# The residual stage of a two-layer graph network: row and attention added by VectorE instead of by TensorE

## Chip, cores and metric

The kernel runs on one core of a Trainium2 chip. The metric is the device time of the whole kernel in microseconds (us), with the inputs and weights in the chip's memory at the start and the result there at the end.

## What is computed

Fifty thousand nodes with 128 features each pass through two graph layers. The stage that the change touches is the end of the first layer's attention: the sum of messages of a node, divided by the sum of its scores, is added to the node's row, and the result goes through a batch norm.

```python
score = K_h[src] * Q_h[dst] / np.sqrt(DH) * E_e
score = jnp.exp(jnp.clip(score.sum(-1, keepdims=True), -5.0, 5.0))
msg = V_h[src] * score
wV = jax.ops.segment_sum(msg, dst, num_segments=N)
Z = jax.ops.segment_sum(score, dst, num_segments=N)
h_attn = (wV / (Z + 1e-06)).reshape(N, D)
h = x + h_attn
h = _batchnorm(h, bn1_g, bn1_b)
h2 = jax.nn.relu(h @ W1 + b1)
h2 = h2 @ W2 + b2
h = h + h2
h = _batchnorm(h, bn2_g, bn2_b)
```

Here x is the normalized and rectified row, which an earlier stage has written to memory as `h_nodes`; H is 8 heads of DH 16 features. The in-degree of each node, which the second layer needs, is counted beside the sums.

## The kernel before

The kernel is a chain of stages with a barrier of all engines between them: `prepare_stage`, `edge_stages`, `residual_stage`, `mlp_stage`, `normed_stage`, `convolution_stage` and `output_stage`. The program is written engine by engine, with semaphores by hand. Inside a stage nothing schedules the work but the order in which each engine's block is written.

**The table.** The edge stages leave one row of 144 numbers for each node in `table`: 128 sums of messages, 8 sums of scores (column `WCOL`) and the count of edges (column `CCOL`).

**Steps.** `residual_stage` goes through the nodes in 98 steps, `NG` = 97 of 512 nodes (128 partitions by 4 nodes) and a last one of 336. The helper `walk` (line 120) writes out each engine's loop: it takes a list of pairs of a lag and a function, and in iteration u it calls each function for step u minus its lag, in the order of the list. Each buffer in on-chip memory (SBUF) is a ring of `RING` = 6 slots; each output of TensorE goes to one of two banks of its output memory (PSUM) in turn. The first `KEPT` = 42 steps leave their result on chip in `resident`; the other 56 write it to memory as `h1T` (a transposed form, features on partitions) and the next stage reads it again.

**One step before**, by engine:
- SyncE (`load`, lines 1186 to 1197): loads the rows `b_h` (256 KB) once TensorE has turned the step six before, and the table's rows `b_acc` (288 KB) once attention of the step six before is done. `store` (line 1199), with a lag of 5, writes `b_h1T` (256 KB) in the steps that are not kept. It stands in the same queue as the loads.
- VectorE: `weights` adds 1e-6 to the 32 sums of scores (line 1233), copies the 4 counts into `in_deg` (line 1235) and takes 32 reciprocals (line 1237); `measure`, with a lag of 3, takes the statistics for the batch norm (line 1245).
- GpSimd: `residual` multiplies the 512 sums of messages of each partition by the reciprocals into `b_attn` (line 1217).
- TensorE: `turn` makes 8 matmuls against the identity, which transpose and add at once: for each of the 4 nodes of a partition, the row starts a sum (line 1279) and attention completes it (line 1280) in the same bank. Each such matmul on 32-bit numbers has two records in the profile, so a step has 16.
- ScalarE: `evacuate` copies the bank (128 x 512) to `resident` or `b_h1T` (line 1263).

Of the kernel before, what the change touches and what calls it, by code (L numbers as in the profile page):

```python
# [1155 lines left out]
def residual_stage(nc, k):  # L1156

    ctx = Stage(nc)
    with ctx:
# [8 lines left out]
        h = sb("h", [P, R, 4, D])  # L1168
        weight = sb("weight", [P, R, 4, H])
        weight_inv = sb("weight_inv", [P, R, 4, H])  # L1170
        attn = sb("attn", [P, R, 4, D])
        h1T = sb("h1T", [P, R, 512])
# [6 lines left out]
        turned, h1T_ready, h1T_measured = sem("turned"), sem("h1T_ready"), sem("h1T_measured")  # L1179
        held, act_held = sem("held"), sem("act_held")  # L1180
        banks = k["bank"][0:2]

        with nc.Block() as block:
            @block.sync
            def _(sp):
                def load(s):
                    free = s.ago(R)
                    if s.had(R):

                        sp.wait_ge(turned, free)  # L1190
# [35 lines left out]
            def _(dve):  # L1226
                def weights(s):
                    r, n = s.rows, s.tiles
                    full, free = s.landed(), s.ago(R)
                    dve.wait_ge(acc_landed[s.slot], full)  # L1230
                    if s.had(R):
                        dve.wait_ge(attn_ready, free)
                    dve.tensor_scalar(weight[0:r, s.slot, 0:n, :], acc[0:r, s.slot, 0:n, WCOL:WCOL + H],
                                      1e-6, None, ALU.add).then_inc(weight_ready, 1)
                    dve.tensor_copy(cols(k["in_deg"], s, 4), acc[0:r, s.slot, 0:n, CCOL]).then_inc(counts_ready, 1)
                    dve.wait_ge(weight_ready, s.done)
                    dve.reciprocal(weight_inv[0:r, s.slot, 0:n, :], weight[0:r, s.slot, 0:n, :])\
                        .then_inc(inv_ready, 1)

# [7 lines left out]
                walk(dve, NG, R, [(0, weights), (3, measure)], NODE_SIZES, KEPT)  # L1247

            @block.scalar
            def _(act):  # L1250
                def evacuate(s):
                    act.wait_ge(turned, s.done)
                    if s.kept:
                        act.sem_inc(act_held, 1)
                        to = resident_cols(k, s)
                    else:
                        to = h1T[:, s.slot, 0:s.width]
                    if s.had_moved:

                        stored, free = s.moved_before(), s.ago(R)  # L1260
                        act.wait_ge(h1T_stored[s.slot], stored)
                        act.wait_ge(h1T_measured, free)
                    act.activation(to, banks[s.bank][:, 0:s.width], ACT.Copy).then_inc(h1T_ready, 1)

                walk(act, NG, R, [(0, evacuate)], NODE_SIZES, KEPT)

            @block.tensor
            def _(pe):
                def turn(s):
                    r = s.rows  # L1270
                    full, free = s.landed(), s.ago(2)
                    pe.wait_ge(h_landed[s.slot], full)
                    pe.wait_ge(attn_ready, s.done)
                    if s.had(2):

                        pe.wait_ge(h1T_ready, free)
                    for j in range(s.tiles):
                        to = banks[s.bank][:, j * r:(j + 1) * r]
                        pe.matmul(to, h[0:r, s.slot, j, :], k["ident"][0:r, 0:r], start=True, stop=False)
                        last = pe.matmul(to, attn[0:r, s.slot, j, :], k["ident"][0:r, 0:r], start=False,  # L1280
                                         stop=True)
                    last.then_inc(turned, 1)

                walk(pe, NG, R, [(0, turn)], NODE_SIZES)
# [672 lines left out]
```

## Time and profile before

| | |
|---|---|
| Median of 3 runs | 3592.93 us (3592.79 to 3594.76) |
| Time of the profiled execution | 3589.25 us |
| Its span | 3587.5 us |
| Granted clock of TensorE, mean of the span | 0.858 |
| Residual stage, first load issued to last store issued | 1915.8 to 2114.2 us |
| TensorE (matmul) busy, whole span | 2506.2 us, 70% |
| VectorE busy | 2456.0 us, 68% |
| ScalarE busy | 1881.1 us, 52% |
| GpSimd busy | 2382.3 us, 66% |

The span is what the profile shows of one execution, and the device time of that same execution is 1.75 us longer; the median of the unprofiled runs is 3.7 us above it. The engines' names in the rows are PE (TensorE matmul), PEld (TensorE weight load), DVE (VectorE), ACT (ScalarE), POOL (GpSimd) and SP (SyncE). Names with b_ belong to the residual stage, d_ to the normed stage and f_ to the output stage; `bank` is PSUM.

### The profile page before, as it was taken

To read this page: it belongs to the slowest core of one execution; us is meant where nothing else is said; L and a number is where in the kernel's file an instruction comes from. 1 tells how busy PE (TensorE), PEld (TensorE's weight loads), DVE (VectorE), ACT (ScalarE), POOL (GpSimd) and SP (SyncE) were. 2 spreads that over 40 slices of the span, in tenths; PEclk is the share of its full clock that TensorE was granted. 3 is DMA by queue.
4 is the path that set the end of the run, shared out by engine and by line. 5 is a ranking of instruction groups with operands and counts; after the bars stand their busy time and mean duration, and the time that the engine had idled before them with its cause. 6 is when DMAs were issued, how large, how long until landed. Compare 5 with 4: busy or idle time off the path is not lost. (4 is left out here: it accounts for less than half of the span.)

```text
span 3587.5 us, 66537 instructions
## 1 busy us (share of the span) xinstructions
PE 2506.2 (70%) x14109; PEld 1930.6 (54%) x14109; DVE 2456.0 (68%) x9937; ACT 1881.1 (52%) x5510; POOL 2382.3 (66%) x2165
## 2 busy tenths in 40 slices
PE   4566666666666666666666989996334777887898
PEld 3455544545554554454456964443222665777888
DVE  9666666666666666666665656666886445567998
ACT  0455555555555555555552334445996012446887
POOL 0577777777777777777774557775731777774343
PEclk9888888888888888888887999997555799999999
DMA  8244444444444444444446950344697223344576
GB/s 334 71 90 90 90 87 86 89 89 90 90 91 88 89 90 89 90 90 87 88 86 204 367 207 1 109 154 147 200 372 261 65 83 104 124 139 144 174 251 222
DMA packets 316343, 486.40 MB, mean 136 GB/s; under 512 B 61963, under 2 KB 138923, under 8 KB 312727
## 3 DMA queue, kind: packets, MB, share of 16 engines
q1 hardware_dynamic: 193364, 350.90, 28.9%
q0 software_dynamic: 106336, 106.13, 16.5%
q10 hardware_dynamic: 16354, 26.27, 2.0%
q8 instruction: 92, 1.51, 0.2%
q14 instruction: 197, 1.61, 0.1%
HBM read 278.83 MB, written 204.24 MB: 135 GB/s over the span
## 5 line engine op out<-in xcount | busy, mean ns | idle before, releaser
L694 POOL DMA_INDIRECT rows_in<-in_x_dram,ends x782 | 768.6, 983 | 345.8 <-issue 237.2
L700 POOL DMA_INDIRECT table<-group,target x391 | 631.5, 1615 | 156.0 <-issue 119.2
L1761 PE MATMUL bank<-e_g,e_hot 128*128 x2344 | 395.0, 318 | 124.1 <-DVE e_hot L1722 109.6
L1632 POOL DMA_INDIRECT order<-pair,order_at x391 | 375.7, 961 | 154.7 <-issue 130.6
L1702 POOL DMA_INDIRECT e_g<-g,e_order x391 | 374.6, 958 | 122.0 <-issue 106.4
L1761 PEld LDWEIGHTS bank<-e_g,e_hot 128*128 128x128 f32 x2344 | 334.2, 209 | 185.0 <-issue 165.5
L1722 DVE TENSOR_SCALAR e_hot<-e_wide,e_key,block_base 128x256 f32<-128x256 f32 x586 | 258.7, 443 | 244.1 <-SPq L1685 96.2
L956 ACT ACTIVATE h<-rows_in,negmean 128x128 f32<-128x128 f32 (+1 forms) x782 | 249.8, 390 | 288.7 <-DVE negmean L747 285.2
L1080 PE MATMUL bank<-message,same 128*128 128x144 f32 (+1 forms) x782 | 190.6, 380 | 239.4 <-issue 119.7
L1063 PE MATMUL bank<-Wkv,hT 128*128 128x256 f32 (+1 forms) x782 | 293.3, 461 | 77.3 <-ACT hT L983 77.3
L1099 PE MATMUL bank<-base_high,ident_h 128*128 128x196 f16 x391 | 114.7, 293 | 318.1 <-DVE chosen L839 311.6
L763 DVE TENSOR_TENSOR same<-bank,dst_f 128x256 f32<-128x256 f32 x196 | 83.0, 424 | 353.0 <-PE bank L1043 327.2
L1080 PEld LDWEIGHTS bank<-message,same 128*128 128x128 f32 (+1 forms) x782 | 141.9, 245 | 283.9 <-issue 143.4
L736 DVE BATCH_NORM_STATS2 stat<-rows_in 128x6 f32<-128x128 f32 (+1 forms) x782 | 170.1, 280 | 160.8 <-DMA rows_in<-in_x_dram,ends 159.9
L1099 PEld LDWEIGHTS bank<-base_high,ident_h 128*128 128x128 f16 x391 | 43.2, 110 | 409.6 <-DVE chosen L839 380.3
L1831 POOL TENSOR_TENSOR f_total<-f_hs,f_h 128x512 f32<-128x512 f32 x98 | 124.9, 1274 | 200.9 <-DVE f_hs L1875 200.9
L1739 ACT ACTIVATE e_acc<-bank 128x256 f32<-128x256 f32 x196 | 75.2, 384 | 348.5 <-PE bank L1761 345.1
L1621 PE MATMUL bank<-ident,d_zn 128*128 128x128 f32 x392 | 108.8, 434 | 175.5 <-ACT d_zn L1534 175.2
L1063 PEld LDWEIGHTS bank<-Wkv,hT 128*128 128x128 f32 (+1 forms) x782 | 137.6, 221 | 136.2 <-ACT hT L983 136.2
L1421 PE MATMUL bank<-c_y,W 128*128 128x512 f32 x392 | 186.4, 599 | 8.4 <-ACT c_y L1368 8.4
L1621 PEld LDWEIGHTS bank<-ident,d_zn 128*128 128x128 f32 x392 | 70.1, 216 | 214.3 <-ACT d_zn L1534 148.9
L948 ACT ACTIVATE q<-bank 128x256 f32<-128x256 f32 x196 | 75.2, 384 | 209.1 <-PE bank L1067 209.1
(229 smaller groups left out, 7535.9 us busy)
## 6 DMA issues: line engine op xcount, KB each, us to landing
table<-a_zeros SPq DMA_DIRECT2D x26, 1084.5 KB
b_acc<-table SPq DMA_DIRECT2D x97, 288.0 KB
attr<-in_edge_attr_dram SPq DMA_DIRECT2D x195, 128.0 KB, 2.1
xn<-in_x_dram SPq DMA_DIRECT2D x97, 256.0 KB
h_nodes<-hn SPq DMA_DIRECT2D x97, 256.0 KB
b_h<-h_nodes SPq DMA_DIRECT2D x97, 256.0 KB
d_xg<-in_x_dram SPq DMA_DIRECT2D x97, 256.0 KB
g<-d_g SPq DMA_DIRECT2D x97, 256.0 KB, 3.9
```

Source lines behind the costliest of these rows:

```text
L694: pool.indirect_dma_start(rows_in[0:s.rows, s.slot, j, end, :], None, x, bass.IndirectOffsetOnAxis(ends[0:s.rows, 2 * s.index + j, end:end ...
L700: pool.indirect_dma_start(table, bass.IndirectOffsetOnAxis(target[0:s.rows, 2 * s.index + j:2 * s.index + j + 1], 0), group[0:s.rows, s.sl ...
L736: last = dve.bn_stats(stat[0:s.rows, s.slot, a, :], rows_in[0:s.rows, s.slot, a // 2, a % 2, :])
L956: last = act.activation(h[0:r, s.slot, a, :], rows_in[0:r, s.slot, a // 2, a % 2, :], ACT.Relu, bias=negmean[0:r, s.slot, a:a + 1])
L1063: pe.matmul(kv[s.slot][0:r, j, :, :].rearrange("p a f -> p (a f)"), hT[:, s.slot, 2 * j, 0:r], k["Wkv"][:, :], start=True, stop=True)
L1080: last = pe.matmul(grp[0:r, j, :], same[0:r, s.slot, j, 0:r], message[0:r, s.slot, j, :], start=True, stop=True)
L1421: last = pe.matmul(up[s.bank][c][:, 0:w], k["W1"][:, c * D:(c + 1) * D], y[:, s.slot, 0:w], start=True, stop=True)
L1621: last = pe.transpose(banks[s.bank][0:r, j * D:(j + 1) * D], zn[:, s.slot, j * r:(j + 1) * r], k["ident"][:, :])
L1632: pool.indirect_dma_start(k["order"], bass.IndirectOffsetOnAxis(k["order_at"][0:r, t:t + 1], 0), k["pair"][0:r, t, :], None).then_inc(stor ...
L1702: pool.indirect_dma_start(g[0:r, t % GR, :], None, k["g"], bass.IndirectOffsetOnAxis(order[0:r, t, 0:1], 0)).then_inc(landed[t % GR], 16)
L1722: dve.tensor_scalar(hot[:, i % HR, :], wide[:, :], key[:, bass.ds(tile, 1)], k["block_base"][:, i:i + 1], ALU.subtract, ALU.is_equal)\
L1761: last = pe.matmul(spans[:, bass.ds(bank + 4 * c, 4), :].rearrange("p a n -> p (a n)"), hot[:, i % HR, c * P:(c + 1) * P], rows, start=Fal ...
```

## The change

The transposition no longer adds. TensorE turns the row and attention separately, into two banks each (`bank_h`, banks 0 and 1; `bank_attn`, banks 2 and 3), with `transpose`, which is one record of the profile per node of a partition. ScalarE copies the turned row from its bank to a new ring `hT`, and VectorE adds the turned attention from its bank to `hT` on the way into `resident` or `b_h1T`. ScalarE takes over the addition of 1e-6 (now an activation with a bias from a new tile `small`) and the copy of the counts. The load of rows waits for the turned row alone.

```diff
@@ -1187,7 +1191,7 @@
                     if s.had(R):
 
-                        sp.wait_ge(turned, free)
+                        sp.wait_ge(h_turned, free)
                     sp.dma_start(h[0:s.rows, s.slot, 0:s.tiles, :], node_rows(k["h"], s))\
                         .then_inc(h_landed[s.slot], 16)
...
@@ -1224,18 +1228,26 @@
             @block.vector
             def _(dve):
-                def weights(s):
+                def invert(s):
                     r, n = s.rows, s.tiles
-                    full, free = s.landed(), s.ago(R)
-                    dve.wait_ge(acc_landed[s.slot], full)
+                    dve.wait_ge(weight_ready, s.done)
                     if s.had(R):
-                        dve.wait_ge(attn_ready, free)
-                    dve.tensor_scalar(weight[0:r, s.slot, 0:n, :], acc[0:r, s.slot, 0:n, WCOL:WCOL + H],
-                                      1e-6, None, ALU.add).then_inc(weight_ready, 1)
-                    dve.tensor_copy(cols(k["in_deg"], s, 4), acc[0:r, s.slot, 0:n, CCOL]).then_inc(counts_ready, 1)
-                    dve.wait_ge(weight_ready, s.done)
+                        dve.wait_ge(attn_ready, s.ago(R))
                     dve.reciprocal(weight_inv[0:r, s.slot, 0:n, :], weight[0:r, s.slot, 0:n, :])\
                         .then_inc(inv_ready, 1)
+
+                def add(s):
+                    w = s.width
+                    dve.wait_ge(turned, s.done)
+                    dve.wait_ge(hT_ready, s.done)
+                    if s.had_moved:
+
+                        dve.wait_ge(h1T_stored[s.slot], s.moved_before())
+                    if s.kept:
+                        dve.sem_inc(held, 1)
+                    to = resident_cols(k, s) if s.kept else h1T[:, s.slot, 0:w]
+                    dve.tensor_tensor(to[:, 0:w], bank_attn[s.bank][:, 0:w], hT[:, s.slot, 0:w], ALU.add)\
+                        .then_inc(h1T_ready, 1)
...
-                walk(dve, NG, R, [(0, weights), (3, measure)], NODE_SIZES, KEPT)
+                dve.memset(small[:, :], 1e-6).then_inc(small_ready, 1)
+                walk(dve, NG, R, [(0, invert), (2, add), (3, measure)], NODE_SIZES, KEPT)
 
             @block.scalar
             def _(act):
+                def weights(s):
+                    r, n = s.rows, s.tiles
+                    full, free = s.landed(), s.ago(R)
+                    act.wait_ge(acc_landed[s.slot], full)
+                    if s.had(R):
+                        act.wait_ge(inv_ready, free)
+                    act.activation(weight[0:r, s.slot, 0:n, :], acc[0:r, s.slot, 0:n, WCOL:WCOL + H], ACT.Identity,
+                                   bias=small[0:r, :]).then_inc(weight_ready, 1)
+                    act.activation(cols(k["in_deg"], s, 4), acc[0:r, s.slot, 0:n, CCOL], ACT.Copy)\
+                        .then_inc(counts_ready, 1)
+
                 def evacuate(s):
...
-                    act.activation(to, banks[s.bank][:, 0:s.width], ACT.Copy).then_inc(h1T_ready, 1)
-
-                walk(act, NG, R, [(0, evacuate)], NODE_SIZES, KEPT)
+                    act.wait_ge(h_turned, s.done)
+                    if s.had(R):
+                        act.wait_ge(h1T_ready, s.ago(R))
+                    act.activation(hT[:, s.slot, 0:s.width], bank_h[s.bank][:, 0:s.width], ACT.Copy)\
+                        .then_inc(hT_ready, 1)
+
+                act.wait_ge(small_ready, 1)
+                walk(act, NG, R, [(0, weights), (1, evacuate)], NODE_SIZES)
 
             @block.tensor
             def _(pe):
-                def turn(s):
+                def turn_h(s):
                     r = s.rows
-                    full, free = s.landed(), s.ago(2)
-                    pe.wait_ge(h_landed[s.slot], full)
+                    pe.wait_ge(h_landed[s.slot], s.landed())
+                    if s.had(2):
+
+                        pe.wait_ge(hT_ready, s.ago(2))
+                    for j in range(s.tiles):
+                        last = pe.transpose(bank_h[s.bank][:, j * r:(j + 1) * r], h[0:r, s.slot, j, :],
+                                            k["ident"][0:r, 0:r])
+                    last.then_inc(h_turned, 1)
+
+                def turn_attn(s):
+                    r = s.rows
                     pe.wait_ge(attn_ready, s.done)
                     if s.had(2):
 
-                        pe.wait_ge(h1T_ready, free)
+                        pe.wait_ge(h1T_ready, s.ago(2))
                     for j in range(s.tiles):
-                        to = banks[s.bank][:, j * r:(j + 1) * r]
-                        pe.matmul(to, h[0:r, s.slot, j, :], k["ident"][0:r, 0:r], start=True, stop=False)
-                        last = pe.matmul(to, attn[0:r, s.slot, j, :], k["ident"][0:r, 0:r], start=False,
-                                         stop=True)
+                        last = pe.transpose(bank_attn[s.bank][:, j * r:(j + 1) * r], attn[0:r, s.slot, j, :],
+                                            k["ident"][0:r, 0:r])
                     last.then_inc(turned, 1)
 
-                walk(pe, NG, R, [(0, turn)], NODE_SIZES)
+                walk(pe, NG, R, [(0, turn_h), (0, turn_attn)], NODE_SIZES)
```

What this does to the order on VectorE, in the loop over the kept steps, is seen first in the kernel before: one step of that engine (ISA rows change a semaphore or wait, REGISTER_ALU rows work out a semaphore's value).

```order
L1233 TENSOR_SCALAR b_weight<-b_acc 128x32
L1235 ISA
L1235 COPY in_deg<-b_acc 128x4
L1236 REGISTER_ALU
L1237 RECIPROCAL b_weight_inv<-b_weight 128x32
L1245 ISA
L1245 BN_STATS bn<-resident 128x6
```

And the same place after the change, one step of VectorE:

```order
L1233 REGISTER_ALU
L1236 RECIPROCAL b_weight_inv<-b_weight 128x32
L1249 ISA
L1249 TENSOR_TENSOR resident<-bank,b_hT 128x512
L1257 ISA
L1257 BN_STATS bn<-resident 128x6
```

Two small operations of VectorE have left the step and one over 512 numbers of each partition stands between the reciprocal and the statistics: it belongs to the step two before that of the reciprocal.

On ScalarE, one step of the same loop before the change was a copy of the bank alone (line 1263). After the change it is this, where the copy belongs to the step before that of the small operations:

```order
L1269 REGISTER_ALU
L1270 ACTIVATE b_weight<-b_acc,b_small 128x32
L1272 ISA
L1272 ACTIVATE in_deg<-b_acc 128x4
L1279 ACTIVATE b_hT<-bank 128x512
```

On TensorE the alternation of lines 1279 and 1280, eight matmuls for a step, has become four transposes of the row and four of attention.

## Rows read from the trace of the kernel before

**Rows 1.** Windows of two stretches: busy us (instructions) by engine, clock, DMA share, GB/s
```profile
1930.00:1950.00 20.00, 20.00 (x182) 20.00 (x180) 13.52 (x45) 6.57 (x11) 11.63 (x12) 1.00 0.93 304
...
2030.00:2050.00 20.00, 19.39 (x157) 17.85 (x155) 11.92 (x40) 5.73 (x10) 10.13 (x10) 1.00 1.05 406
```

**Rows 2.** Groups of instructions, whole span: busy us, mean ns, idle before and its releaser
```profile
L1279 PE MATMUL bank<-ident,b_h 128*128 128x128 f32 (+1 forms) x784 | 157.9, 283 | 21.1 <-POOL b_attn L1217 20.6
...
L1217 POOL TENSOR_TENSOR b_attn<-b_acc,b_weight_inv 128x512 f32<-128x512 f32 x98 | 103.8, 1059 | 101.1 <-DVE b_weight_inv L1237 101.1
```

**Rows 3.** Waits, 1916 to 2003 us, then 2003 to 2114 us: total us, times, longest
```profile
DVE b_weight L1233 <- DMA b_acc<-table: 13.4, 6, 8.9
...
DVE b_weight L1233 <- DMA b_acc<-table: 45.6, 50, 2.0
```

**Rows 4.** Timeline of VectorE, steps kept on chip: start us, us, engine, line, operation
```profile
1958.80 0.69 DVE L1245 BATCH_NORM_STATS2 bn<-resident  x1 [0.65 <-ACT resident L1263]
1959.41 0.16 DVE L1233 TENSOR_SCALAR b_weight<-b_acc 128x32 f32<-128x32 f32 x1
```

**Rows 5.** Register operations of the statistics line: count, ns min/median/max
```profile
L1245 DVEq FUSED_REGOPS  x72: 57/75/111, 1937.1 to 2108.1; - x72
```

**Rows 6.** Timeline of VectorE, later steps of the same stage
```profile
2007.36 0.35 DVE L1237 RECIPROCAL b_weight_inv<-b_weight 128x32 f32<-128x32 f32 x1
2007.63 0.63 DVE L1245 BATCH_NORM_STATS2 bn<-b_h1T 128x6 f32<-128x512 f32 x1
```

**Rows 7.** Timeline of VectorE, then of GpSimd, in the output stage
```profile
3279.41 0.69 DVE L1893 TENSOR_TENSOR f_res<-bank,resident 128x512 f32<-128x512 f32 x1 [1.80 <-PE bank L1928]
3280.01 0.68 DVE L1875 TENSOR_TENSOR f_hs<-f_total,in_deg 128x512 f32<-128x512 f32 x1
3280.80 1.79 DVE L1881 TENSOR_TENSOR f_times<-f_hs,f_h 128x512 f32<-128x512 f32 x1
...
3280.77 1.27 POOL L1831 TENSOR_TENSOR f_total<-f_hs,f_h 128x512 f32<-128x512 f32 x1 [3.72 <-DVE f_hs L1875]
```

**Rows 8.** Timeline at the stage's start (VectorE, ScalarE) and at step 41
```profile
1923.27 0.30 DVE L1233 TENSOR_SCALAR b_weight<-b_acc 128x32 f32<-128x32 f32 x1 [0.88 <-DMA b_acc<-table]
...
1924.76 0.37 DVE L1233 TENSOR_SCALAR b_weight<-b_acc 128x32 f32<-128x32 f32 x1 [0.81 <-DMA b_acc<-table]
...
1927.39 0.60 ACT L1263 ACTIVATE resident<-bank 128x512 f32<-128x512 f32 x1 [1.81 <-PE bank L1280]
...
1998.93 0.60 ACT L1263 ACTIVATE resident<-bank 128x512 f32 x1 [1.19 <-PE bank L1280]
```

**Rows 9.** Timeline of TensorE, start of the output stage
```profile
3272.67 1.11 PE L1912 MATMUL bank<-ident,f_times 128*128 128x128 f32 x4 [9.20 <-DVE f_times L1881]
...
3276.07 1.06 PE L1912 MATMUL bank<-ident,f_total 128*128 128x128 f32 x4
3276.93 0.64 PE L1926 MATMUL bank<-Ws,f_bothT 128*128 128x128 f32 x2
...
3279.09 0.60 PE L1912 MATMUL bank<-ident,f_times 128*128 128x128 f32 x4
3279.53 0.60 PE L1912 MATMUL bank<-ident,f_total 128*128 128x128 f32 x4
```

**Rows 10.** Windows of the same start, then of the normed stage (columns as in rows 1)
```profile
3276.00:3278.00 2.00, 2.00 (x13) 2.00 (x12) 1.60 (x1) 2.00 (x6) 1.06 (x1) 0.57 0.00 0
3278.00:3280.00 2.00, 2.00 (x21) 2.00 (x20) 0.59 (x1) 1.78 (x5) 0.00 (x0) 1.00 0.04 8
...
2500.00:2520.00 20.00, 7.80 (x28) 5.01 (x28) 16.32 (x88) 19.09 (x49) 15.33 (x16) 0.50 0.60 185
```

**Rows 11.** Timeline of the stage's last step, GpSimd and VectorE
```profile
2109.98 1.06 POOL L1217 TENSOR_TENSOR b_attn<-b_acc,b_weight_inv 84x512 f32<-84x512 f32 x1 [0.49 <-DVE b_weight_inv L1237]
...
2113.86 0.51 DVE L1245 BATCH_NORM_STATS2 bn<-b_h1T 128x6 f32<-128x336 f32 x1 [0.64 <-ACT b_h1T L1263]
```

**Rows 12.** A small step of ScalarE in an edge stage (columns as in rows 2)
```profile
L969 ACT ACTIVATE message<-clipped 128x16 f32<-128x16 f32 x196 | 42.3, 216 | 219.8 <-DVE clipped L796 218.6 <-issue 1.1
```

More of the change, by code:

```diff
@@ L1168, in residual_stage @@
         h = sb("h", [P, R, 4, D])
+        small = sb("small", [P, 1])
+        small_ready = sem("small_ready")
         weight = sb("weight", [P, R, 4, H])
@@ L1171, in residual_stage @@
         attn = sb("attn", [P, R, 4, D])
+        hT = sb("hT", [P, R, 512])
         h1T = sb("h1T", [P, R, 512])
@@ L1178, in residual_stage @@
         counts_ready = sem("counts_ready")
-        turned, h1T_ready, h1T_measured = sem("turned"), sem("h1T_ready"), sem("h1T_measured")
-        held, act_held = sem("held"), sem("act_held")
-        banks = k["bank"][0:2]
+        turned, h_turned, hT_ready = sem("turned"), sem("h_turned"), sem("hT_ready")
+        h1T_ready, h1T_measured = sem("h1T_ready"), sem("h1T_measured")
+        held = sem("held")
+        bank_h, bank_attn = k["bank"][0:2], k["bank"][2:4]
         with nc.Block() as block:
@@ L1245, in measure @@
                     dve.bn_stats(stat_cols(k["bn1"], s), of).then_inc(h1T_measured, 1)
-                walk(dve, NG, R, [(0, weights), (3, measure)], NODE_SIZES, KEPT)
+                dve.memset(small[:, :], 1e-6).then_inc(small_ready, 1)
+                walk(dve, NG, R, [(0, invert), (2, add), (3, measure)], NODE_SIZES, KEPT)
             @block.scalar
             def _(act):
-                def evacuate(s):
[L1252 to L1262, printed above, removed]
-                    act.activation(to, banks[s.bank][:, 0:s.width], ACT.Copy).then_inc(h1T_ready, 1)
```

## The prediction

> **What bounds the kernel now.** The stages are parted by barriers, so the change is worth what it does inside the residual stage, some 198 us of 3587.5. I read first the windows of that stage [rows 1]. It has two halves. In the steps that are kept on chip TensorE is busy for all of the 20 us at the full granted clock (1.00, its level of 2.4 GHz), while VectorE has a third of its time free, ScalarE two thirds, and the transfers run at 304 GB/s. In the later steps, which also store 256 KB each, the transfers run at 406 GB/s and TensorE has small gaps.
>
> Then the starts of ScalarE's copies [rows 8]: step 1 at 1927.39, step 41 at 1998.93, so 71.54 us for 40 steps, **1.79 us a step**. Matmuls of line 1279 are 784 in all, 8 a step [rows 2], and line 1280 has as many; 16 records in 1.79 us are 0.112 us each. TensorE sets the pace here. The waits say the same: VectorE waited for a load of the table 6 times in the first half, and 50 times in the second [rows 3]. For the second half the bytes give the pace: 288 + 256 + 256 KB are 819,200 bytes, at 406 GB/s **2.02 us a step**. That half is bound by transfers, which the change neither adds to nor takes from.
>
> So the first half can gain, down to whatever is next, and the second half can't gain but can lose.
>
> **TensorE's part.** The change turns 16 records of a step into 8 transposes. At the full clock four of them start within 0.44 us (3279.09 to 3279.53) [rows 9], so eight take 0.88 us. TensorE would be free for half of its time.
>
> **VectorE's part: the next bound.** What counts is the time from one start to the next. A reciprocal takes 0.27 us of that (2007.36 to 2007.63) [rows 6], the statistics 0.61 us (1958.80 to 1959.41) [rows 4]. The new addition is seen nowhere in this stage; the nearest row is the output stage's sum of a bank and an on-chip tensor of the same shape, 0.60 us (3279.41 to 3280.01) [rows 7]. That is 1.48 us. The semaphores' values cost register operations of 75 ns [rows 5]; if one a step isn't hidden, 1.555 us. The two small operations that leave VectorE are not in this sum.
>
> **The loads' part.** A kept step loads 544 KB, 557,056 bytes. At 406 GB/s, the best rate of the rows, that is 1.37 us; at the stage's start, where VectorE waited for loads alone, the table's pieces came 1.49 us apart (1923.27, 1924.76) [rows 8]. Both lie under VectorE's 1.555. I take **1.555 us** for a kept step, with 1.48 as the low end. As the high end I take 1.72, from the rival of the low clock below.
>
> **What is hidden.** ScalarE gets two small operations. The nearest row has 0.216 us [rows 12]; with the copy of 0.60 [rows 8] a step is 1.03 us, under 1.555, and costs nothing; were each as long as 0.48, ScalarE would come level with VectorE. GpSimd's product is the same, 1.06 us [rows 2]. The memset of one number per partition runs while the first loads are on their way. The new waits form a ring over three steps: product, transposes of attention, transposes of the next row, copy, 1e-6, reciprocal, product. By the rows it is 0.44 + 0.44 + 0.60 + 0.22 + 0.35 + 1.06 = 3.1 us, with some 0.6 for six handovers 3.7 us, over three steps 1.2 us a step: it doesn't decide.
>
> **The sum.**
> - Kept steps 2 to 41: 39 intervals x (1.79 - 1.555) = 9.2 us.
> - The start: the third, fourth and fifth tables land at 1923.27, 1924.76 and, at the same distance, 1926.25; with 0.22 for the 1e-6 and 0.27 for the reciprocal, the addition of step 2 can start at 1926.7. Before, the copy of step 2 came 1.79 us after 1927.39, at 1929.2. Two steps of 16 records at the low clock had caused that. Gain 2.5 us, counted 2.4.
> - The end: the last product is done at 2109.98 + 1.06 = 2111.04 and the last statistics start at 2113.86 [rows 11], after a full turn of 16 records and a copy. Now four transposes (0.44, and about 0.25 for the last to come out) and an addition of 0.69: 2112.5. Gain 1.3 us.
> - The second half: its first steps live on six steps of loads in stock. Those could run at 1.79 instead of 2.02, worth up to 6 x 0.23 = 1.4 us, and the stock will be thinner when the first half runs faster. Loss 1.0 us.
>
> Together 9.2 + 2.4 + 1.3 - 1.0 = **11.9 us**. Against the profiled execution of 3589.25 us that is 3577.35; the median of the runs shown stands 3.7 us above it, so the forecast for the median is 3592.9 - 11.9 = **3581.0 us**. With 1.48 for a step and no loss of stock it is 15.8 us, 3577.
>
> **Rival 1: TensorE's clock stays low.** The stage would have only transposes. In the normed stage, where TensorE does 4 transposes a step and nothing else, the clock is 0.50, the level of 1.2 GHz, throughout [rows 10]. The Trainium skill, page "TensorE: Matmul & The Clock Gate", section "Part 4: PE-mode transpose", says that transposes don't engage the full clock as matmuls do. At the low clock four transposes take 0.86 us (3276.07 to 3276.93) [rows 9], eight 1.72 us, so the kept steps gain 39 x 0.07 = 2.7, the start 2.4 and the end 0.9: 6.0 us, **3586.9**. Against it: in the output stage transposes ran from 3272.67, the first matmul came at 3276.93 [rows 9], and the clock rose inside the window that ends at 3278, which reads 0.57 [rows 10]. Less than 1.1 us of matmuls, after two groups of eight transposes, was enough, so transposes seem to count. And at the low clock TensorE would be busy without a break, unlike in the normed stage, where it is for 7.8 of 20 us. By the skill's rule the sum would be 6.0, by the row 11.9. Chance 22%.
>
> **Rival 2, the slower side: the addition and GpSimd's product get in each other's way.** In the output stage VectorE's product of two on-chip tensors takes 1.79 us while GpSimd works (3280.77, 1.27 us), where a like one beside an idle GpSimd takes 0.68 [rows 7]: 1.11 us more. If the addition suffered so, a VectorE step would be 1.48 + 1.11 = 2.59 us, over both bounds: 42 x 0.80 + 56 x 0.57 = 65.5 us, less 1.3 at the end, **3657**. It decides from an addition of 0.60 + (1.79 - 1.555) = 0.84 us on. Against it: one operand comes from PSUM, and the statistics, with one on-chip operand, take the same 0.69 us in the midst of GpSimd's products; but no row shows a sum from a bank beside a product of GpSimd. The Trainium skill, page "SBUF — State Buffer", section "Who interferes with whom", says that a VectorE instruction with two SBUF inputs contends with a GpSimd instruction that reads SBUF, and that one with at most one SBUF input, outside the two-port modes, does not. By that rule this rival is out; without it the row of 1.79 us is the upper bound of the addition. Chance 6%.
>
> **Rival 3: the stores hold the loads back.** In SyncE's queue the store of a step stands ahead of the loads of the step six later. It waited for ScalarE's copy; now it waits for an addition that VectorE issues only after the reciprocal two steps on: 2 x 2.02 + 0.22 + 0.27 + 0.69 = 5.2 us after the table landed. Before, it was about 0.16 + 0.17 + 0.35 + 1.06 + 1.79 + 0.60, 4.1 us. If the second half were a ring of latencies and not a full transfer system, 1.1 us more over six steps would be 0.18 a step, 56 x 0.18 = 10 us: 3591. The rate of 406 GB/s at a DMA share of 1.05 against 0.93 [rows 1] says that it is full. Chance 8%.
>
> **Rival 4: nothing comes of it.** The kept steps stay near 1.79 us by some sum of handovers; only start and end are left, 3.7 less 1.0: 3590. VectorE's third of free time [rows 1] speaks against it, the long chain of four engines for it. Chance 6%.
>
> **The numbers.** The forecast has 58%. The range runs from 3577, VectorE's lower end, to 3590, which takes in the low clock and most of rivals 3 and 4; contention and the far ends are outside. A change of 0.2%, 7.2 us, is about what can be told from none here, so faster means under 3585.7: nearly all of the forecast and a quarter of rivals 1 and 3, 64%. Slower is contention and little else, 8%. The rest, 28%, is within 0.2%.
>
> **What would show it.** Right: ScalarE's or VectorE's starts some 1.55 us apart in the kept steps; transposes of 0.11 us at a clock of 1.00; the new addition 0.6 to 0.7 us beside GpSimd's 1.06; the second half still 2.02 us a step at over 400 GB/s; VectorE nearly without gaps in the first half, or waiting for ScalarE's 1e-6, whose own wait is the load. Wrong: a clock of 0.50 in the stage with TensorE full; an addition over 0.84 us; fewer GB/s in the second half; or a kept step at 1.7 us or more with no engine full, which would mean that a ring of waits is longer than I summed it.

## The result and the profile after

| | before | after |
|---|---|---|
| Median | 3592.84 us (6 runs) | 3574.01 us (6 runs, 3572.73 to 3581.66) |
| Ratio, with its 95% interval | | 0.9952 [0.994, 0.9965] |
| Time of the profiled execution | 3589.25 us | 3574.94 us |
| Its span and clock | 3587.5 us, 0.858 | 3573.2 us, 0.855 |

The change makes the kernel about 0.5% faster, 18.8 us by the medians. The forecast of 3581.0 us had the direction, and its gain of 11.9 us was too small by over a third; the result lies below the low end of the range, 3577.

In the profiled executions the residual stage, from the first load of rows to the start of the batch norm's aggregation in the next stage, took 200.9 us before (1915.84 to 2116.77) and 183.5 after (1918.5 to 2101.95): 17.5 us less. The next stage up to its own aggregation is 347.2 and 345.9 us. The two spans differ by 14.3 us only, because in this one execution the edge stages, which are the same code, took some 2.7 us more, and all that follows the stage 0.5 us more; in the repeat below the span was 3567.4. So the account is made inside the stage.

The windows after the change (columns as in rows 1), two in the kept steps and one in the later ones:

```profile
1930.00:1950.00 20.00, 14.32 (x104) 11.06 (x104) 18.78 (x40) 12.57 (x40) 13.76 (x13) 1.00 1.05 389
1950.00:1970.00 20.00, 15.78 (x114) 12.14 (x115) 20.00 (x44) 14.02 (x43) 14.82 (x14) 1.00 1.05 388
...
2030.00:2050.00 20.00, 13.50 (x77) 10.65 (x75) 15.09 (x30) 8.49 (x28) 10.57 (x10) 0.83 1.05 404
```

Against [rows 1], TensorE is no longer full (20.00 to 15.78 us), VectorE is now full, and at the same time the DMA share rose from 0.93 to 1.05: the kept steps stand at two limits at once. The clock stayed at 1.00, with transposes alone. The later steps move as many GB/s as before, 404 for 406.

Three steps of VectorE in the kept half (start, duration, operation):

```profile
1949.83 0.34 DVE L1236 RECIPROCAL b_weight_inv<-b_weight 128x32 f32<-128x32 f32 x1
1950.09 0.63 DVE L1249 TENSOR_TENSOR resident<-bank,b_hT 128x512 f32 x1
1950.63 0.68 DVE L1257 BATCH_NORM_STATS2 bn<-resident  x1
1951.23 0.34 DVE L1236 RECIPROCAL b_weight_inv<-b_weight 128x32 f32<-128x32 f32 x1
1951.48 0.63 DVE L1249 TENSOR_TENSOR resident<-bank,b_hT 128x512 f32 x1
1952.02 0.68 DVE L1257 BATCH_NORM_STATS2 bn<-resident  x1
1952.62 0.34 DVE L1236 RECIPROCAL b_weight_inv<-b_weight 128x32 f32<-128x32 f32 x1
```

From reciprocal to reciprocal it is 1.40 and 1.39 us, without a gap: 0.26 to the addition, 0.54 to the statistics, 0.60 to the next reciprocal. No time is lost to semaphore values. The addition lasts 0.63 us while GpSimd's product, in the rows below, keeps its 1.06:

```profile
1950.33 1.06 POOL L1221 TENSOR_TENSOR b_attn<-b_acc,b_weight_inv 128x512 f32<-128x512 f32 x1 [0.34 <-DVE b_weight_inv L1236]
1951.72 1.06 POOL L1221 TENSOR_TENSOR b_attn<-b_acc,b_weight_inv 128x512 f32<-128x512 f32 x1 [0.34 <-DVE b_weight_inv L1236]
```

ScalarE at the same place shows the other limit, since it starts each step when the table has landed:

```profile
1950.47 0.32 ACT L1270 ACTIVATE b_weight<-b_acc,b_small 128x32 f32<-128x32 f32 x1 [0.24 <-DMA b_acc<-table]
1950.70 0.19 ACT L1272 ACTIVATE in_deg<-b_acc 128x4 f32 x1
1951.18 0.60 ACT L1279 ACTIVATE b_hT<-bank 128x512 f32<-128x512 f32 x1 [0.29 <-PE bank L1294]
1951.99 0.32 ACT L1270 ACTIVATE b_weight<-b_acc,b_small 128x32 f32<-128x32 f32 x1 [0.22 <-DMA b_acc<-table]
```

The waits of 1916 to 1985 us (total, times, longest; the longest is the first load) say how often that is so: 41 times in 42 steps. Before, VectorE was the engine that read the table first, and it had 6 such waits [rows 3].

```profile
ACT b_weight L1270 <- DMA b_acc<-table: 41.1, 41, 22.3
```

**Where the time came from**, by the starts of ScalarE's copies before and of VectorE's additions after, both from the stage's first load of rows:

| Part | before | after | gain | forecast |
|---|---|---|---|---|
| Start, to step 2 | 13.34 us | 11.57 | 1.8 | 2.4 |
| Steps 2 to 41, each | 1.788 | 1.457 | 12.9 | 9.2 |
| Step 41 to 42 | 1.63 | 1.43 | 0.2 | |
| Steps 42 to 92, each | 2.040 | 2.027 | 0.65 | -1.0 |
| Steps 92 to 97 | 10.83 | 8.84 | 2.0 | 1.3 |
| Sum | | | 17.6 | 11.9 |

The 1.457 us hold one step of 2.71 us (its load was late by 1.14 to 1.44 us); without such a step it is near 1.43. 557,056 bytes in 1.43 us are 390 GB/s, close to the 388 and 389 of the windows.

### The profile page after: what moved, and what is told of

Same layout as the page of the kernel before. It is cut to its first block and busy times, and to the rows that moved or that the text cites. A ratio compares the mean times of both kernels' runs of the same rounds, so it can differ in the third digit from the quotient of the medians.

```text
span 3573.2 us, 65261 instructions
## 1 busy us (share of the span) xinstructions
PE 2430.9 (68%) x13325; PEld 1840.4 (52%) x13325; DVE 2487.9 (70%) x9840; ACT 1912.7 (54%) x5706; POOL 2381.8 (67%) x2165
## 3 DMA queue, kind: packets, MB, share of 16 engines
q0 software_dynamic: 106336, 106.13, 17.5%
q8 instruction: 91, 1.49, 0.2%
## 5 line engine op out<-in xcount | busy, mean ns | idle before, releaser
L1458 PE MATMUL bank<-c_hidden,W 128*128 128x512 f32 x392 | 183.5, 591 | 0.0
```

Source lines behind the costliest of these rows:

```text
L1458: last = pe.matmul(down[s.bank][:, 0:w], k["W2"][:, c, :], hidden[:, s.slot, c, 0:w], start=c == 0, stop=c == 1)
```

## The experiments

Medians, and ratios to the kernel before measured on the same chip. "Kept step" is the mean distance from step 2 to step 41, "later step" from step 42 to 92.

**The changed kernel again.**

> The changed kernel once more, to narrow the interval and to see whether the gain lies in the residual stage alone. Both theories: 17 to 19 us under the kernel before; the stage (first load of rows to the last statistics) 181 to 182 us against 198.5; kept steps with starts of the addition 1.43 us apart.

Measured: 3573.89 us, ratio 0.995 [0.9936, 0.9964]; kept step 1.437 us, later step 2.030, the stage 183.1 us. The gain and its places repeat.

**The two small steps back on VectorE.** ScalarE only copies; VectorE adds 1e-6 and copies the counts ahead of the reciprocal, as before the change.

```diff
...
-                walk(act, NG, R, [(0, weights), (1, evacuate)], NODE_SIZES)
+                walk(act, NG, R, [(0, evacuate)], NODE_SIZES)
```

> The 1e-6 and the copy of the counts go back to VectorE; transposes and addition stay. By the theory that VectorE's step (0.26 + 0.54 + 0.60 = 1.40 us) lies just under the loads' 1.43 us, it becomes 0.07 + 0.13 more, 1.60 us, and sets the kept step: 40 x 0.17 = 7 us slower than the changed kernel, some 3581. By the rival that the gain comes from the shorter TensorE step alone: no more than 2 us slower.

Measured: 3583.13 us, ratio 0.9973 [0.996, 0.9985]. VectorE has no gap, and its step grows from 1.40 to 1.65 us, 0.20 of it by the two operations (0.07 and 0.13 to the next start) and the rest mostly by an addition of 0.58 for 0.54:

```profile
1950.35 0.16 DVE L1237 TENSOR_SCALAR b_weight<-b_acc 128x32 f32<-128x32 f32 x1
1950.42 0.16 DVE L1239 COPY in_deg<-b_acc 128x4 f32 x1
1950.55 0.35 DVE L1241 RECIPROCAL b_weight_inv<-b_weight 128x32 f32<-128x32 f32 x1
1950.82 0.67 DVE L1254 TENSOR_TENSOR resident<-bank,b_hT 128x512 f32 x1
1951.40 0.68 DVE L1262 BATCH_NORM_STATS2 bn<-resident  x1
1952.00 0.16 DVE L1237 TENSOR_SCALAR b_weight<-b_acc 128x32 f32<-128x32 f32 x1
```

VectorE's step sets the pace as soon as it is over the loads' 1.43 us. Half of the change's gain depends on the two small operations having left it.

**Half of the rows' loads in the kept steps.** Two of each partition's four nodes are loaded and used twice; the other two are left out of the sum.

```diff
-                    sp.dma_start(h[0:s.rows, s.slot, 0:s.tiles, :], node_rows(k["h"], s))\
+                    part = 2 if s.kept else s.tiles
+                    sp.dma_start(h[0:s.rows, s.slot, 0:part, :], node_rows(k["h"], s)[:, 0:part, :])\
...
```

> In the 42 kept steps only half of the rows of each step is loaded (128 instead of 256 KB) and turned twice, so the result of these steps leaves out the other half. If loads set the kept step at 1.43 us and VectorE lies at 1.40, the step falls to 1.40 and no further: 1 to 2 us faster than the changed kernel. If loads were the only bound and VectorE's starts merely follow, it falls to 1.2 us or less: 9 us faster.

Measured: 3571.29 us, ratio 0.9945 [0.9929, 0.9961]; kept step 1.394 us and even, with ScalarE's wait for the table gone. The window shows VectorE alone full, and the transfers below their limit:

```profile
1950.00:1970.00 20.00, 16.01 (x116) 12.38 (x116) 20.00 (x44) 13.18 (x44) 15.00 (x15) 1.00 0.96 306
```

**Statistics of 128 of the 512 columns in the kept steps** (the rest is left out of the batch norm).

```diff
+                    if s.kept:
+                        of = of[:, 0:D]
                     dve.bn_stats(stat_cols(k["bn1"], s), of).then_inc(h1T_measured, 1)
```

> In the 42 kept steps the statistics read 128 of the 512 columns (the rest is left out of the batch norm's mean and variance), which takes some 0.4 us off VectorE's step. If loads set the kept step: unchanged at 1.43 us and the time within 1 us of the changed kernel. If VectorE sets it and the loads only follow its pace: 1.1 to 1.2 us a step, 10 us faster.

Measured: 3572.07 us, ratio 0.9942 [0.9927, 0.9958]; kept step 1.457 us (1.42 at the median), not shorter than the changed kernel's, though VectorE now has gaps:

```profile
1950.00:1970.00 20.00, 15.74 (x115) 11.92 (x113) 16.32 (x44) 13.09 (x42) 14.83 (x15) 1.00 1.06 389
```

A shorter VectorE step gives nothing, a shorter load gives 0.04 to 0.06 us. Over the whole of the kept steps the loads are the limit at 1.43 us, and VectorE stands right behind at 1.39: many single steps run at VectorE's 1.39 or 1.40, and late loads lift the mean.

**Both together**, with the same parts left out.

> The edits of the half row loads and of the part statistics together (both leave out the same parts as before). By the theory of two bounds side by side, loads at 1.43 us and VectorE at 1.40, both are now lower: loads 1.43 x 416/544 = 1.09 us, VectorE 0.26 + 0.54 + 0.20 = 1.0 us, and the step falls to the next bound, between 1.1 us (ScalarE's three operations, GpSimd's 1.06) and 1.25 us (the ring of waits): 7 to 12 us faster than the changed kernel. By the rival that a ring of waits of 1.4 us paces the steps: unchanged.

Measured: 3568.01 us, ratio 0.9933 [0.9912, 0.9954]; kept step 1.277 us, from 1.0 to 1.7. The step stays above the expected 1.1 to 1.25 us, and the gain over the changed kernel, some 5.5 us, below the expected 7. ScalarE waits for the table only 3 times from 1940 to 1980 us (1.6 us in all), and VectorE is busy for 17.7 of 20 us, so neither old limit sets the pace. GpSimd's products run in threes without a pause (3.4 us) and then wait for the reciprocal (0.2 to 0.4 us). That fits a limit made of products and the ring of handovers, summed as 1.2 us in the prediction; no run parts the two.

**VectorE adds two on-chip operands.** ScalarE also copies the turned attention, to a new tile `aT`.

```diff
...
-                    dve.tensor_tensor(to[:, 0:w], bank_attn[s.bank][:, 0:w], hT[:, s.slot, 0:w], ALU.add)\
+                    dve.tensor_tensor(to[:, 0:w], aT[:, s.bank, 0:w], hT[:, s.slot, 0:w], ALU.add)\
...
```

> ScalarE copies the turned attention to an on-chip tile too, and VectorE adds two on-chip operands instead of one and a bank. If an addition of two on-chip operands waits for GpSimd's product as in the output stage, it takes up to 1.0 us more than its 0.63, VectorE's step 2.0 to 2.6 us and the kernel is 20 to 60 us slower than the changed one. If it doesn't, ScalarE's step of 0.22 + 0.10 + 0.50 + 0.50, some 1.35 us, stays under the loads and nothing moves by more than 2 us.

Measured: 3586.17 us, ratio 0.9984 [0.9974, 0.9994]; kept step 1.762 us. The addition takes 0.68 us, as in the run with the small steps on VectorE (0.67), but GpSimd's product grows (busy, mean ns; waits, from 1950 to 1980 us):

```profile
L1223 POOL TENSOR_TENSOR b_attn<-b_acc,b_weight_inv 128x512 f32<-128x512 f32 x18 | 24.6, 1365 | 7.3 <-DVE b_weight_inv L1238 4.4 <-PE bank L1314 2.2
...
L1251 DVE TENSOR_TENSOR resident<-b_aT,b_hT 128x512 f32 x18 | 12.2, 678 | 0.0
```

This kernel changes two things, the operand and a second copy in the ring, so the next one separates them.

**The same with no second copy.** VectorE adds the turned row to itself; attention is left out of the sum, and every engine's list of work is the changed kernel's.

```diff
-                    dve.tensor_tensor(to[:, 0:w], bank_attn[s.bank][:, 0:w], hT[:, s.slot, 0:w], ALU.add)\
+                    dve.tensor_tensor(to[:, 0:w], hT[:, s.slot, 0:w], hT[:, s.slot, 0:w], ALU.add)\
```

> VectorE adds the turned row to itself, both operands on chip, with every wait as in the changed kernel; attention is left out of the result. If VectorE with two on-chip operands and GpSimd's product hold each other up, VectorE's addition or GpSimd's 1.06 us grows by up to 0.6 us, and with the addition in the middle of each product the kept step goes to 1.7 us or more: 10 us or more slower than the changed kernel. If only the operation that starts second waits a little (0.28 us, as GpSimd's 1.34 us in the run with a second copy), the step stays under 1.5 us and the time within 3 us.

Measured: 3574.62 us, ratio 0.995 [0.9933, 0.9966], kept step 1.480 us, 1.46 to 1.47 where it runs evenly. Groups from 1950 to 1980 us:

```profile
L1221 POOL TENSOR_TENSOR b_attn<-b_acc,b_weight_inv 128x512 f32<-128x512 f32 x21 | 28.8, 1369 | 2.0
L1249 DVE TENSOR_TENSOR resident<-b_hT 128x512 f32 x21 | 14.4, 688 | 0.0
```

With two on-chip operands on VectorE, GpSimd pays: 1.37 us for 1.06. The price is 0.31 us on GpSimd, not 1.11 on VectorE as I had taken from [rows 7], and GpSimd then runs without a pause and takes the loads' place as the limit, a few hundredths above them. Why VectorE paid in the output stage and does not pay here, no run shows. The kernel with two copies has the same product of 1.37 us and a kept step 0.28 us longer, so most of its loss comes with the second copy and its waits, not with the contention alone; which of the waits it is was not parted. The Trainium skill, page "SBUF — State Buffer", section "Who interferes with whom", says that a VectorE instruction with two SBUF inputs contends with a GpSimd instruction that reads SBUF and one with at most one does not; the traces agree: 1.37 us for the product in the first case, 1.06 in the second.

**The addition written in four runs of 128** (three-dimensional operands, the same numbers).

```diff
-                    dve.tensor_tensor(to[:, 0:w], bank_attn[s.bank][:, 0:w], hT[:, s.slot, 0:w], ALU.add)\
+                    of3 = [v.rearrange("p (t f) -> p t f", t=4)
+                           for v in (to[:, 0:w], bank_attn[s.bank][:, 0:w], hT[:, s.slot, 0:w])]
+                    dve.tensor_tensor(of3[0], of3[1], of3[2], ALU.add)\
```

> The addition written over four runs of 128 instead of 512 in a row, as the output stage's sum is (0.60 us from start to start, 0.68 long). If the four runs make that difference, the addition goes from 0.54 to 0.60 us, VectorE's step to 1.46 us, over the loads' 1.43: 1 to 2 us slower. Otherwise 0.54 and no change.

Measured: 3573.3 us, ratio 0.9942 [0.9926, 0.9959]; the addition lasts 0.628 us at the median, as written in one run. The form of the operands doesn't matter.

**TensorE turns with matmuls again** (two records each), still into separate banks.

```diff
-                        last = pe.transpose(bank_h[s.bank][:, j * r:(j + 1) * r], h[0:r, s.slot, j, :],
-                                            k["ident"][0:r, 0:r])
+                        last = pe.matmul(bank_h[s.bank][:, j * r:(j + 1) * r], h[0:r, s.slot, j, :],
+                                         k["ident"][0:r, 0:r], start=True, stop=True)
...
```

> Everything as changed, but TensorE turns row and attention with matmuls against the identity, two records each, instead of transposes. If the shorter TensorE step is what frees the kept steps, TensorE is back at 16 records x 0.112 = 1.79 us, and the time within 3 us of the kernel before, 3588 to 3592. If the other moves (addition, small operations) gave part of it, the kept step stays under 1.75 us.

Measured: 3589.35 us, ratio 0.9992 [0.9983, 1.0002]; kept step 1.787 us, later step 2.054, TensorE full with 182 records in 20 us, as in [rows 1]:

```profile
1950.00:1970.00 20.00, 20.00 (x182) 20.00 (x181) 17.84 (x35) 10.03 (x34) 11.99 (x12) 1.00 0.94 310
```

So what frees TensorE in the kept steps is the record saved by `transpose`. That VectorE adds takes the place of the sum in TensorE's bank; with the records back it gains nothing by itself.

**The kernel before, with the small steps on ScalarE.**

```diff
...
-                walk(act, NG, R, [(0, evacuate)], NODE_SIZES, KEPT)
...
+                walk(act, NG, R, [(0, weights), (2, evacuate)], NODE_SIZES, KEPT)
```

> The kernel before with one part of the change alone: 1e-6 and counts on ScalarE; TensorE turns and adds as before. Both theories: TensorE holds the kept step at 1.79 us, the time is within 2 us of the kernel before. A gain of over 4 us would say that the small operations had held up something that the waits don't show.

Measured: 3592.64 us, ratio 1.0 [0.999, 1.001]. Alone, that part gives nothing, as TensorE stays full.

**The later steps: SyncE's store one or two steps earlier.** The lag of `store` decides how many loads stand ahead of it in the queue.

```diff
-                walk(sp, NG, R, [(0, load), (5, store)], NODE_SIZES, KEPT)
+                walk(sp, NG, R, [(0, load), (3, store)], NODE_SIZES, KEPT)
```

> In SyncE's queue each store stands two steps earlier, so loads run 4 instead of 6 steps ahead in the second half; the kept steps have no store. If the transfers' rate sets that half and the queue has time in hand, the changed kernel's 2.03 us a step stands until the time in hand is gone: a table is issued some 6.7 us after the one four steps before landed and has 8.1 - 6.7 = 1.4 us to land, too little, so 2.2 to 2.5 us a step and 10 to 25 us slower. If depth didn't matter at all: unchanged.

> As the run with a lag of 3, with one step less taken away: a table has 10.1 - 6.7 = 3.4 us to land. If 3.4 us is enough (the first table of the stage took 3.6 us from issue to use): 0 to 5 us slower than the changed kernel; if the queue at full rate needs its 5 us, 2.15 us a step and 7 us slower.

Measured: lag 3, 3617.3 us, ratio 1.0073 [1.0056, 1.009]; lag 4, 3593.8 us, ratio 1.0007 [0.9998, 1.0017]. That is 43 and 20 us above the changed kernel, more than expected, and only in the later steps. The transfers are below their rate there (275 GB/s in the window below; 322 to 350 with lag 4), and the granted clock is lower too, 0.50 with lag 3 and 0.67 to 0.74 with lag 4. Lag 3:

```profile
2030.00:2050.00 20.00, 13.62 (x56) 10.82 (x56) 9.99 (x21) 6.30 (x21) 6.69 (x7) 0.50 0.83 275
```

The later steps, once they run evenly (steps 48 to 92), take 2.908, 2.449 and 2.069 us with lags 3, 4 and 5. A load of a step stands behind the store of the step 4, 5 or 6 before it. Times these, the steps give 11.6, 12.2 and 12.4 us: a ring of waits (load, the chain of four engines up to the addition, store, next load) of some 12 us. With lags 3 and 4 the lower clock is part of its length: four transposes take 0.91 us for 0.49 (rows further below). With the lag of 5 the ring may be the limit too; the next four kernels ask that.

**A lag of 6, fewer bytes, and the kernel before with both lags.** These four tell ring and transfers apart. With lag 6 the loads of the step six on stand ahead of the store. The kernel with half of the rows' loads in the later steps leaves out two nodes of four there.

> The changed kernel with SyncE's store one step later still (lag 6 for 5), so that the loads of the step six on stand ahead of the store of a step. Theory A, the later steps of the changed kernel are a ring (the loads of step v+6 stand behind the store of v, which waits for the addition of v), and a store lag of 3, 4 and 5 gave 4, 5 and 6 steps in 11.4 to 12.2 us: with 7 steps in some 12.2 us a step would take 1.74 us instead of 2.03, and 56 steps would be 16 us shorter: about 3558 us. Theory B, by now the transfers' 819,200 bytes a step are the bound, at some 404 GB/s: the step stays 2.02 to 2.03 us, and the time 3572 to 3576 us. I take B for the likelier, 2 to 1.

> The changed kernel, whose later steps load only 128 KB of rows for 256 (the other half of the nodes' rows takes the first half's place and is left out of the sum). Bytes of a later step fall from 819,200 to 688,128. Theory A, ring of waits: a step stays near 2.0 us, at most 0.05 us less for the quicker load, and the time above 3571 us. Theory B, transfers: 688,128 bytes at 404 GB/s are 1.70 us, 56 x 0.32 = 18 us less: about 3556 us.

> The kernel before, with the store lag at 6 for 5. Its ring is shorter than that of the changed kernel by about 1.1 us (no addition two steps on), so if the changed kernel's second half is bound by transfers, this one's is all the more: the step stays 2.04 us and the time within 2 us of the kernel before. Theory A (ring): up to 14 us less.

> The kernel before, with the store lag at 4 for 5. The changed kernel lost 20 us by this. If its ring is longer than that of the kernel before by the wait for the addition, 1.1 us, five steps take 10.9 us here for 12.0: 2.18 us a step, 56 x 0.14 = 8 us more, about 3600 us. If the wait for the addition plays no part, it loses the same 20 us: 3612 us.

| Kernel | median us | ratio | steps 48 to 92, each |
|---|---|---|---|
| changed, lag 6 | 3570.18 | 0.9947 [0.9932, 0.9962] | 2.057 us |
| changed, half loads later | 3561.93 | 0.9914 [0.99, 0.9929] | 1.856 |
| before, lag 6 | 3589.45 | 0.9998 [0.9989, 1.0008] | 2.060 |
| before (lag 5) | | | 2.074 |
| before, lag 4 | 3596.1 | 1.0017 [1.0007, 1.0026] | 2.146 |

The ring with lag 6 would allow 12.2 / 7 = 1.74 us, and the step stays at 2.06; fewer bytes make it shorter. So transfers set it, in both kernels. 819,200 bytes in 2.06 us are 398 GB/s. With half of the rows' loads the step falls by 0.21 us and not by the 0.32 that the bytes at 404 GB/s would give. Two of its windows:

```profile
2030.00:2050.00 20.00, 11.55 (x87) 9.03 (x86) 15.77 (x32) 9.43 (x31) 10.68 (x11) 1.00 0.99 354
2050.00:2070.00 20.00, 12.09 (x88) 9.19 (x87) 16.64 (x34) 9.87 (x33) 11.52 (x11) 1.00 1.04 379
```

The DMA share is nearly that of the changed kernel (1.05) at fewer GB/s, so the engines are about as busy with these shorter loads: 688,128 bytes at 379 GB/s are 1.82 us of the 1.856. Nothing shows that the ring makes up the rest: from 2020 to 2080 us SyncE waited 1.9 us for additions, where in the changed kernel it was 8.4, and ScalarE still waited for the table in every step.

The kernel before, with lag 4, takes 5 x 2.146 = 10.7 us for five steps, 1.5 us less than the changed kernel's 12.2. Its windows read 369 and 388 GB/s at a share of 1.02 and 1.04, so it is partly bound by transfers, and 10.7 us is the most that its ring can be. The longer ring of rival 3 is there, but not all of the 1.5 us is the wait for the addition: the changed kernel ran at a clock of 0.67 to 0.74 there, the kernel before at 1.00. At lag 5 the ring was at most 10.7 / 6 = 1.79 us a step before. After the change, 12.2 / 6 = 2.04 would be just below the transfers' 2.06, but the kernel with half loads did six steps in 11.1 us at this lag, so with its shorter loads and a clock of 1.00 the ring is 1.86 or less. How much room lag 5 leaves is therefore open. The interval with lag 6 overlaps that of the changed kernel, so no run shows it faster.

## Why the prediction missed

- **What bounded the kept steps, and that they would gain:** right. TensorE was full at 1.79 us; with the matmuls put back the whole gain went.
- **The step that failed: "I take 1.555 us for a kept step", with VectorE next and both prices of the loads under it.** VectorE's step is 1.395 us (the kernel with half of the loads). Two terms were too long. The register operation of 0.075 us is hidden: a reciprocal starts 0.60 us after the statistics, as in [rows 4]. And the addition takes 0.54 us from its start to the next one, not the 0.60 of [rows 7]. What makes that difference stays open. It is not what stands behind: with the same statistics behind it the addition takes 0.54 to 0.56 us in 29 of 34 steps from 1935 to 1985 us and 0.58 or 0.61 in the others, and 0.58 in the rows of the run with the small steps on VectorE. Nor is it the form of the operands. So the order of the two limits turned over: the loads, which I had bounded at 1.37 to 1.49 us, became the first, at 1.43. 39 steps at 1.788 less 1.457 are 12.9 us, not 9.2.
- **The low end** failed with it: 1.48 us was taken as VectorE's floor, with the addition at the 0.60 of one row, and VectorE's real step is 0.085 below it. The loads' lower price of 1.37 would have given 39 x 0.42 = 16.4 us for these steps, and a low end of 3573 that held the result. That price was low by itself (1.43 measured).
- **The start**, 1.8 us for 2.4, was over-estimated a little: the addition of step 2 came 11.6 us after the first load, not 10.9 (1926.7 less 1915.84).
- **The second half** was to lose 1.0 us and gained 0.65. I let the stock of loaded steps shrink and cost time. It did shrink, to three fast steps for six, but these run at 1.40 us now instead of 1.79, and steps 42 to 48 took 10.3 us for 10.7; from there on the transfers set 2.069 us for 2.074. In the repeat steps 42 to 48 took 10.7 us and the half still gained 0.5, so that it gained is seen twice, and where it did is not settled.
- **The end** gave 2.0 us for 1.3. The 2.0 us go to the last addition; the forecast went to the start of the last statistics, and to there it is some 1.5. The tail was foreseen too short: the last statistics start about 2.1 us after the last product (2096.31 + 1.06) and not 1.46, because the last three steps follow one another at VectorE's pace. Their additions start 1.14 and 1.19 us apart, with no reciprocal between them. So the tail gave 0.7 us, and about as much came from the steps before it, which the forecast left out. The rows of the end:

```profile
2095.88 0.35 DVE L1236 RECIPROCAL b_weight_inv<-b_weight 84x32 f32<-84x32 f32 x1
2096.15 0.62 DVE L1249 TENSOR_TENSOR b_h1T<-bank,b_hT 128x512 f32<-128x512 f32 x1
2096.70 0.68 DVE L1257 BATCH_NORM_STATS2 bn<-b_h1T 128x6 f32<-128x512 f32 x1
2097.29 0.67 DVE L1249 TENSOR_TENSOR b_h1T<-bank,b_hT 128x512 f32<-128x512 f32 x1
2097.88 0.68 DVE L1257 BATCH_NORM_STATS2 bn<-b_h1T 128x6 f32<-128x512 f32 x1
2098.48 0.48 DVE L1249 TENSOR_TENSOR b_h1T<-bank,b_hT 128x336 f32<-128x336 f32 x1
```

The sum accounts for the difference: 3.7 + 0.2 more in the kept steps, 0.6 less at the start, 1.65 more in the second half and 0.7 at the end are 5.7 us, from 11.9 to 17.6. The medians differ by 18.8 us, and their interval, 0.35% to 0.6% or 12.6 to 21.6 us, holds 17.6.

- **Rival 1, the low clock:** it did not come in the kept steps (1.00 in the windows, TensorE busy for 14 to 16 of 20 us). The stage began at the low level (0.50 from 1920 to 1925 us), and the clock rose with nothing but transposes on TensorE: 0.60 from 1925 to 1930 us, 1.00 from there. The Trainium skill's page "TensorE: Matmul & The Clock Gate", section "Part 4: PE-mode transpose", has transposes not engage the full clock; the trace of this stage disagrees, with transposes only and a clock of 1.00. In the later steps it fell at times:

```profile
2039.69 0.66 PE L1305 MATMUL bank<-ident,b_attn 128*128 128x128 f32 x4 [0.89 <-POOL b_attn L1221]
2040.18 0.60 PE L1294 MATMUL bank<-ident,b_h 128*128 128x128 f32 x4
2041.73 1.11 PE L1305 MATMUL bank<-ident,b_attn 128*128 128x128 f32 x4 [0.95 <-POOL b_attn L1221]
2042.64 1.06 PE L1294 MATMUL bank<-ident,b_h 128*128 128x128 f32 x4
```

  Four transposes are 0.49 us long, from start to start, at the one level and 0.91 at the other. Eight are 1.0 or 1.8 us, both under the transfers' 2.06, and the step's length doesn't show it.
- **Rival 2, contention:** not there with one operand in PSUM; with two on chip it is, at under a third of the price and on the other engine.
- **Rival 3, the longer ring:** the mechanism is there: at lag 4 the ring is longer by 1.5 us or more, for my 1.1, with the lower clock in it. At the lag of 5 its price is nil, because the ring before had at least 0.28 us a step to spare. "A full transfer system" was the right reason to give it little.
- **Rival 4, nothing comes of it:** it is out, as the kept steps fell from 1.788 to 1.457 us.

## What to carry to other kernels

When one engine is relieved, price each next limit by its own two ends and let the lowest ends speak together: here 1.395 and 1.43 us lay within 3% of one another, and the one put "under" the other set the pace. A row of the same operation in another place is one sample of the distance to the next start. Even in one kernel that of the addition was 0.54 to 0.61 us, so take it as a range and not as a value. In a queue that carries loads and stores in order, write down the ring (latency of all steps from a load to the store that lets the next one go) and divide it by the steps in flight, beside the bytes' time: the room between the two says how much latency a change may add for nothing. The ring's length has to be taken at the setting in question, as clock and loads are part of it.

## What the runs showed of the hardware

- Reads alone come at 388 and 389 GB/s with a DMA share of 1.05 (kept steps), reads with a third of writes at 404 to 406 with the same share. I had taken the second rate as the first one's best case.
- Transposes of 32-bit numbers alone raised the granted clock from 0.50 to 1.00 at the stage's start and held it there for tens of microseconds. In the later steps, where TensorE waits for products, the windows read 0.83 or 1.00, and 0.50 with a lag of 3.
- In this stage VectorE's addition of two on-chip operands lengthens GpSimd's product from 1.06 to 1.37 us, and itself takes 0.69 us, which an addition with one operand in PSUM also takes at times.
- One lag of a store in a shared queue was worth 20 us of 3574 in the changed kernel when taken away (6 in the kernel before), and nothing that can be told when added.
- Loads of half the rows' bytes kept the DMA share at 0.99 to 1.04 while moving 354 to 379 GB/s, for 404 at 1.05 with the whole rows.
